# Where the experts' weights become bf16: all eight ahead in memory, or five ahead and three in the fetch

### Which function is being tuned?

```python
q, k, v = rope(x @ Wq + bq), rope(x @ Wk + bk), x @ Wv + bv        # 16 heads of 64
x = layernorm(x + softmax(causal(q k^T / 8)) v @ Wo + bo)
logits = relu(x @ Wr1 + br1) @ Wr2 + br2                            # 8 experts
tg, ti = top_k(softmax(logits), 2); tg = softmax(tg / 2)
out = silu(x @ Ws1 + bs1) @ Ws2 + bs2                               # shared expert, 1024-4096-1024
for e in range(8):
    h = silu(x @ We1[e] + be1[e]) @ We2[e] + be2[e]
    out = out + sum(tg * (ti == e)) * h
y = layernorm(x + out)
```

### What does the change do?

Only experts 0 to 4 (and the shared one) get bf16 copies, in `wxe`. For every piece of a block's weights GpSimd now issues two indirect DMAs: one from `wxe`, which moves something only where the block's expert is one of the five, and, after waiting for its landing, one from the f32 input, converting on the way into the ring, which moves something only where it is one of the other three. A second table of indices, `widl`, is made for it. The pieces are 2 MB instead of 1 MB, so 8 per block instead of 16, and the input is laid out for it. TensorE waits for both DMAs of a piece.

The loads of `wo` and of the router's weights are issued in the first stage, ahead of the first conversion (`wv_sb` has a buffer of its own now). Conversions: the shared expert in the first stage, as before; two experts in attention (at pairs 1 and 4; before, four at 1, 3, 5 and 7); none in the third stage (before, one); three in the fourth (as before), the first of them after `ringB` has the shared expert's second half. The zeros of `xs` are written during attention from a buffer of their own (before, in the first stage, ahead of the load of `bvb`). The third stage loads `ringA` one piece per token tile from the third tile on, instead of all at its start.

```diff
+EARLY = 5
-    din("wr", [NE, 16, 128, 4096])
+    din("wr", [NE, 8, 128, 8192])
...
                 for j in range(1, NCH):
                     wqk_load(j)
+                for k in range(8):
+                    pool.dma_start(out=wo_sb[:, k * D:(k + 1) * D],
+                                   in_=d["wo"][k * 128:(k + 1) * 128, :]).then_inc(wo_ld, 16)
...
                 cast_expert(pool, 0)
...
-                    if j % 2 == 1:
-                        cast_expert(pool, (j + 1) // 2)
-                    if j == 3:
-                        for k in range(8):
-                            pool.dma_start(out=wo_sb[:, k * D:(k + 1) * D],
-                                           in_=d["wo"][k * 128:(k + 1) * 128, :]).then_inc(wo_ld, 16)
...
+                    if j in (1, 4):
+                        cast_expert(pool, (j + 2) // 3)
...
-                cast_expert(pool, 5)
                 pool.wait_ge(bb_ld, 32)
...
-                for c in range(8):
-                    sp.dma_start(out=ringA[:, c * 4096:(c + 1) * 4096], in_=wsh[c]).then_inc(ws_ld[c], 16)
                 for tt in range(NT):
+                    if 2 <= tt < 10:
+                        c = tt - 2
+                        sp.dma_start(out=ringA[:, c * 4096:(c + 1) * 4096], in_=wsh[c // 2][:, (c % 2) * 4096:(c % 2 + 1) * 4096]).then_inc(ws_ld[c], 16)
...
-                cast_expert(pool, 6)
+
+                for c in range(8, 16):
+                    pool.wait_ge(ws_ld[c], 16)
+                cast_expert(pool, 3)
                 pool.wait_ge(pos_rdy, 1)
...
-                cast_expert(pool, 7)
-                cast_expert(pool, 8)
+                cast_expert(pool, 4)
+                cast_expert(pool, 5)
...
-                    for c in range(16):
-                        if c < 8:
-                            pool.wait_ge(h_mm, (96 if b == 0 else 128 + 32 * (b - 1)) + 4 * c + 4)
+                    for c in range(8):
+                        if c < 4:
+                            pool.wait_ge(h_mm, (96 if b == 0 else 128 + 32 * (b - 1)) + 8 * c + 8)
                         elif b == 0:
                             pool.wait_ge(s_mm, 32)
                         else:
-                            pool.wait_ge(y_mm, 16 * (b - 1) + 2 * (c - 7))
+                            pool.wait_ge(y_mm, 16 * (b - 1) + 4 * (c - 3))
+
                         pool.indirect_dma_start(
-                            out=wslot(c), out_offset=None, in_=wex,
-                            in_offset=bass.IndirectOffsetOnAxis(
-                                ap=widx[:, b * 16 + c: b * 16 + c + 1], axis=0),
-                            bounds_check=last_row, oob_is_err=False).then_inc(w_ld[c], 16)
+                            out=wpair(c), out_offset=None, in_=wxe,
+                            in_offset=bass.IndirectOffsetOnAxis(ap=widx[:, b * 8 + c: b * 8 + c + 1], axis=0),
+                            bounds_check=last_early, oob_is_err=False).then_inc(w_ld[c], 16)
+                        pool.wait_ge(w_ld[c], 32 * b + 16)
+                        pool.indirect_dma_start(
+                            out=wpair(c), out_offset=None, in_=wrows,
+                            in_offset=bass.IndirectOffsetOnAxis(ap=widl[:, b * 8 + c: b * 8 + c + 1], axis=0),
+                            bounds_check=last_row,
+                            oob_is_err=False).then_inc(w_ld[c], 16)
...
                         if oc % 4 == 0:
-                            pe.wait_ge(w_ld[c], 16 * (b + 1))
+                            pe.wait_ge(w_ld[c // 2], 32 * (b + 1))
```

More of the change, by code:

```diff
@@ L57, in build_nc @@
     y = nc.dram_tensor("y", [S, D], F32, kind="ExternalOutput").ap()
-    wsh = nc.dram_tensor("wsh", [16, 128, 4096], BF16).ap()
-    wex = nc.dram_tensor("wex", [8 * 16 * 128, 4096], BF16).ap()
-    wexv = wex.rearrange("(e c p) f -> e c p f", e=8, c=16)
+    wrows = d["wr"].rearrange("e c p f -> (e c p) f")
+    wsh = nc.dram_tensor("wsh", [8, 128, 8192], BF16).ap()
+    wxe = nc.dram_tensor("wxe", [EARLY * 8 * 128, 8192], BF16).ap()
+    wxev = wxe.rearrange("(e c p) f -> e c p f", c=8, p=128)
     x2d = nc.dram_tensor("x2d", [S, D], F32).ap()
@@ L78, in build_nc @@
     wr_ld = sem("wr_ld")
-    cast_done = [sem(f"cast_done{e}") for e in range(NE)]
+    cast_done = [sem(f"cast_done{e}") for e in range(EARLY + 1)]
     bq_sb = E(nc.sbuf_tensor("bq_sb", [128, 8], F32))
@@ L93, in build_nc @@
     pos_i = E(nc.sbuf_tensor("pos_i", [128, 32], I32))
-    widx = E(nc.sbuf_tensor("widx", [128, NB * 16], I32))
+    widx = E(nc.sbuf_tensor("widx", [128, NB * 8], I32))
+    widl = E(nc.sbuf_tensor("widl", [128, NB * 8], I32))
     bidx = E(nc.sbuf_tensor("bidx", [128, 2 * NB], I32))
@@ L125, in build_nc, with cast_quarter @@
     CONST_ALL = 16 * len(consts)
+    def cast_quarter(pool, e, q):
+        dst = wsh if e == 0 else wxev[e - 1]
+        pool.dma_start(out=dst[2 * q:2 * q + 2].rearrange("c p (f i) -> p c f i", i=1024),
+                       in_=d["wr"][e][2 * q:2 * q + 2].rearrange("c p (f i) -> p c f i", i=1024)
+                       ).then_inc(cast_done[e], 16)
     def cast_expert(pool, e):
-        dst = wsh if e == 0 else wexv[e - 1]
         for q in range(4):
-            pool.dma_start(out=dst[4 * q:4 * q + 4].rearrange("c p (f i) -> p c f i", i=1024),
-                           in_=d["wr"][e][4 * q:4 * q + 4].rearrange("c p (f i) -> p c f i", i=1024)
-                           ).then_inc(cast_done[e], 16)
+            cast_quarter(pool, e, q)
     pP = [st_A.enter_context(nc.psum_tensor(f"pP{i}", [128, 512], F32)) for i in range(2)]
@@ L213, in build_nc @@
         xst = vbuf
-        wv_sb = wo_sb
+        wv_sb = ph.enter_context(nc.sbuf_tensor("wv_sb", [128, 8 * D], BF16))
         bvb = ph.enter_context(nc.sbuf_tensor("bvb", [128, D], F32))
-        zeros = bvb.bitcast(BF16)
         pX = [ph.enter_context(nc.psum_tensor(f"pX{i}", [128, D], BF16)) for i in range(3)]
@@ L219, in build_nc @@
         x_ld = [sem(f"x_ld{g}") for g in range(4)]
-        zero_rdy = sem("zero_rdy")
-        xs_zero = sem("xs_zero")
         bv_ld = sem("bv_ld")
@@ L234, in _ @@
                     sp.dma_start(out=dst[:, :], in_=src).then_inc(const_ld, 16)
[L235 to L239, removed]
                 sp.dma_start(out=bvb[:, :], in_=d["bv"].broadcast_to([128, D])).then_inc(bv_ld, 16)
@@ L257, in _ @@
                                    in_=d["wv"][k * 128:(k + 1) * 128, :]).then_inc(wv_ld, 16)
-                pool.memset(zeros[:, :], 0.0).then_inc(zero_rdy, 1)
                 pool.memset(ones_bb[:, :], 1.0)
@@ L261, in _ @@
                     wqk_load(j)
+                for k in range(8):
+                    pool.dma_start(out=wo_sb[:, k * D:(k + 1) * D],
+                                   in_=d["wo"][k * 128:(k + 1) * 128, :]).then_inc(wo_ld, 16)
+                for j2 in range(2):
+                    pool.dma_start(out=wr1_sb[:, j2 * 1024:(j2 + 1) * 1024],
+                                   in_=d["wr1r"][j2].rearrange("p k c -> p (k c)")).then_inc(wr_ld, 16)
+                for k2 in range(2):
+                    pool.dma_start(out=wr2_sb[:, k2 * 8:(k2 + 1) * 8],
+                                   in_=d["wr2"][k2 * 128:(k2 + 1) * 128, :]).then_inc(wr_ld, 16)
                 cast_expert(pool, 0)
@@ L338, in build_nc @@
         pC = [ph.enter_context(nc.psum_tensor(f"pC{i}", [128, 512], F32)) for i in range(2)]
+        zeros = ph.enter_context(nc.sbuf_tensor("zeros", [128, D], BF16))
+        zero_rdy = sem("zero_rdy")
+        xs_zero = sem("xs_zero")
         exp_rdy = sem("exp_rdy")
@@ L361, in _ @@
                 for j in range(1, NCH):
-                    if j % 2 == 1:
-                        cast_expert(pool, (j + 1) // 2)
-                    if j == 3:
-                        for k in range(8):
-                            pool.dma_start(out=wo_sb[:, k * D:(k + 1) * D],
-                                           in_=d["wo"][k * 128:(k + 1) * 128, :]).then_inc(wo_ld, 16)
-                        for j2 in range(2):
-                            pool.dma_start(out=wr1_sb[:, j2 * 1024:(j2 + 1) * 1024],
-                                           in_=d["wr1r"][j2].rearrange("p k c -> p (k c)")).then_inc(wr_ld, 16)
+                    if j in (1, 4):
+                        cast_expert(pool, (j + 2) // 3)
                     for i in range(8):
                         rope_pool(pool, 8 * j + i)
-                for k2 in range(2):
-                    pool.dma_start(out=wr2_sb[:, k2 * 8:(k2 + 1) * 8],
-                                   in_=d["wr2"][k2 * 128:(k2 + 1) * 128, :]).then_inc(wr_ld, 16)
+            @blk.sync
+            def _(sp):
+                sp.wait_ge(zero_rdy, 1)
+                xsz = xs.rearrange("(p r) d -> p (r d)", p=128)
+                for c in range(NB * BT // 128):
+                    sp.dma_start(out=xsz[:, c * D:(c + 1) * D], in_=zeros[:, :]).then_inc(xs_zero, 16)
+                sp.wait_ge(xs_zero, 16 * (NB * BT // 128))
```

(48 more changed lines are left out.)

### What did one profiled run look like?

How to read it: one execution, slowest core, us unless ns; L and a number is a source line. 1 busy time by engine, 2 the same in 40 slices (tenths; PEclk the granted TensorE clock), 3 DMA queues, 4 the chain that set the end, 5 groups by cost and what they waited for, 6 DMA issues and landing times. The chain is left out here.

```text
span 3465.8 us, 37912 instructions; the slowest of 8 cores (3394.9 to 3465.8 us)
## 1 busy us (share of the span) xinstructions
PE 2354.3 (68%) x14060; PEld 1367.5 (39%) x14226; DVE 605.7 (17%) x815; ACT 833.0 (24%) x1280; POOL 790.5 (23%) x753
## 2 busy tenths in 40 slices
PE   4487878600021376137359989999999999999960
PEld 2233333200000132013124457676767676767640
DVE  2256565400011330000000000000000000000016
ACT  1056666600000131002011213232323131313122
POOL 5034334100001320120000023232323332333212
PEclk8799999855555688669679999999999999999985
DMA  9999999999999669879995378115258134711138
GB/s 214 146 104 102 103 103 102 114 140 149 103 113 127 147 146 149 141 152 121 119 118 113 131 267 295 32 44 183 86 188 275 31 106 163 237 32 44 32 107 300
DMA packets 141152, 466.20 MB, mean 135 GB/s; under 512 B 46400, under 2 KB 46896, under 8 KB 103856
## 3 DMA queue, kind: packets, MB, share of 16 engines
q0 software_dynamic: 90512, 336.08, 58.5%
q1 hardware_dynamic: 50464, 127.68, 11.8%
HBM read 805.43 MB, written 224.92 MB: 297 GB/s over the span
## 5 line engine op out<-in xcount | busy, mean ns | idle before, releaser
L890 PE MATMUL p<-xT,ringA 128*128 128x256 bf16 x5888 | 652.8, 273 | 33.0 <-ACT h L940 32.5
L910 PE MATMUL p<-ringB,h 128*128 128x512 bf16 x2875 | 639.0, 379 | 3.6
L890 PEld LDWEIGHTS p<-xT,ringA 128*128 128x128 bf16 x5888 | 575.4, 98 | 111.6 <-issue 39.5
L940 ACT ACTIVATE h<-p,b1g 128x256 bf16<-128x256 f32 x736 | 343.6, 473 | 1021.8 <-PE p L890 999.6
L875 PE MATMUL p<-ringB,h 128*128 128x512 bf16 x1004 | 244.3, 405 | 276.8 <-DVE misc L1075 245.2
L910 PEld LDWEIGHTS p<-ringB,h 128*128 128x128 bf16 x2944 | 286.2, 98 | 332.0
L435 ACT ACTIVATE et<-pS,cst 128x1024 bf16<-128x1024 f32 (+1 forms) x320 | 324.0, 1076 | 165.8 <-PE pS L388 131.0
L822 POOL DMA_INDIRECT ringA<-wex,widx x184 | 183.6, 998 | 514.9 <-PE p L890 401.8
L599 PE MATMUL pO<-wo_sb,ctx 128*128 128x512 bf16 x249 | 65.5, 420 | 345.1 <-DMA wr_sb<-wr 314.3
L822 POOL DMA_INDIRECT ringB<-wex,widx x184 | 183.2, 996 | 509.3 <-PE p L910 448.3
L875 PEld LDWEIGHTS p<-ringB,h 128*128 128x128 bf16 x1024 | 104.4, 103 | 415.1 <-issue 309.7
(11 more groups left out here) (139 smaller groups left out, 1440.7 us busy)
## 6 DMA issues: line engine op xcount, KB each, us to landing
wex<-wr POOLq DMA_DIRECT2D x32, 4096.0 KB, 252.5
hs<-misc SPq DMA_DIRECT2D x92, 256.0 KB
wsh<-wr POOLq DMA_DIRECT2D x4, 4096.0 KB, 204.2
xs<-bvb SPq DMA_DIRECT2D x23, 512.0 KB, 34.0
xT<-xs SPq DMA_DIRECT2D x23, 512.0 KB
xres<-x SPq DMA_DIRECT2D x16, 512.0 KB, 11.8
ringA<-wsh SPq DMA_DIRECT2D x8, 1024.0 KB, 119.7
x2d<-x2o SPq DMA_DIRECT2D x16, 512.0 KB, 3.8
```

The source lines that it names most:

```text
L890: mm = pe.matmul(p1[i % 3][:, 0:BT], wslot(c)[:, (oc % 4) * 1024 + k * 128:(oc % 4) * 1024 + k * 128 + 128], xbT[b % 2][:, k * BT:(k + 1) ...
L910: mm = pe.matmul(p2[v % 4][:, :], h[:, kc * BT + t * 128: kc * BT + t * 128 + 128], wslot(c)[:, k8 * 512:(k8 + 1) * 512], start=(kc == 0), ...
L940: act.activation(out=h[:, oc * BT:(oc + 1) * BT], in_=p1[i % 3][:, 0:BT], func=AF.Silu, bias=b1g[b % 2][:, oc:oc + 1]).then_inc(h_rdy, 1)
```

### How fast was the old version?

| | before |
|---|---|
| time, median of 3 runs (lowest to highest) | 3452.5 us (3443.7 to 3671.35) |
| the profiled execution | 3467.35 us, span of its slowest core 3465.8 us |
| TensorE matmul busy | 2354.3 us, 68% |
| matmuls of the blocks, first and second layer (L890, L910) | 652.8 us and 639.0 us |
| DMA issued by GpSimd (q0) | 336.08 MB, 58.5% of 16 engines' span |
| DMA issued by SyncE (q1) | 127.68 MB, 11.8% |
| conversions | 36 of 4096 KB each (bf16 side); the 32 of `wex` take 252.5 us from issue to landing, median |
| HBM read, written | 805.43 MB, 224.92 MB |

### What was expected?

The prediction took the DMA engines to bound the kernel before the blocks and TensorE in them; 3452.5 us less 414 saved plus 190 for converting fetches gave about 3,230 us, range 3,120 to 3,370.

### Did it help?

Faster: a run takes 5.2% less time than it did.

| | before | after |
|---|---|---|
| median (lowest to highest) | 3493.64 us of 4 runs (3443.7 to 3671.35) | 3268.09 us of 4 runs (3262.91 to 3351.48) |
| ratio | | 0.9477, 95% interval 0.9447 to 0.9506 |
| span of the slowest core, profiled | 3465.8 us | 3266.7 us |
| q0 over the span | 336.08 MB, 58.5% | 285.78 MB, 49.6% |
| HBM read, written | 805.43 MB, 224.92 MB | 1476.51 MB, 174.59 MB |

The kernel is 5.2% faster.

The account below looks back on a forecast made before the run.

Parts of the forecast that it names:

- The mechanism named at its head: Before the blocks the DMA engines set the pace; in the 23 blocks TensorE does, 1,338 us, 58 us each.
- The 314 us at the start of the third stage: TensorE's wait for the router's last weights, queued behind conversions; they are there when attention ends, so all 314 us go.
- The gain ahead of the shared expert: Savings before the shared expert's stage: router weights' wait 314 us, bv wait 40, third stage 60; sum 414 us.
- The wait for the load of bv: This load stood behind the zeros; some 40 of its 45.7 us wait go.
- The third stage: It took 270 us for 99 us of matmuls, partly against a conversion no longer there; 60 us taken off.
- The shared expert's stage "left as it is": Three conversions before and after, same scatter between them; its 750 us and 245 us of accumulator waits stay unchanged.
- Converting fetches, 190 us: Three expert changes in the blocks fetch f32, streaming 141 to 187 us; 40 to 85 us each unhidden, 190 in all.
- The bf16 fetches still fit under two blocks.: In the blocks, fetching an expert's bf16 copy stays hidden under two blocks' work; no cost was added.
- The other way named: Eight cores' converting fetches run at half of 103 GB/s, costing some 690 us; about 3,730 us; slower by over 2%: 0.04.

### Why the prediction came out as it did

The forecast was 3,230 us in a range of 3,120 to 3,370; measured were 3268.09 us, with a ratio of 0.9477 (0.9447 to 0.9506). The mechanism named at its head was right for the part ahead of the blocks, where the full DMA engines set the pace. In the blocks TensorE sets it only while the weights are there in time, and after the change it stood 181 us for them. The main cause of the gain is that the conversions of three experts, twelve DMAs of 41 us each or some 490 us of full DMA engines by the 103 GB/s of the kernel before (an estimate), are no longer ahead of the blocks. With the number of conversions cut but the loads of the output projection's and the router's weights left in their old order the kernel took 3275.5 us, ratio 0.946; with the loads in the new order and all eight experts converted it took 3431.9 us, ratio 0.995. Going from five experts ahead to three brought the blocks another 218 us forward on one core, and cost 68 us in them. What the later zeros and the piecewise loading of the ring's first half add was not tried alone. Of the steps:

- **The 314 us at the start of the third stage.** The prediction said that they go because the router's weights are there when attention ends. They went, but the order of the loads was not the reason. With the order alone, the third stage began at 675 us and took until 1217, against 1263 before: the layernorm waited for the rows of x, whose 512 KB loads took 64 us to land beside the same conversions (5.8 us in the changed kernel). A wait on a full resource is a symptom; removing it moves it. With fewer conversions the queue is empty when attention ends, and the old order is as good.
- **The gain ahead of the shared expert.** Three terms, 314, 40 and 60 us, made 414; 475 us were measured on one core. Two were sized too small. The wait for the load of bv was put at 40 us, and attention's first product with V came 54 us earlier (at 138 instead of 193 us). The third stage was put at 60 us, and it fell by 113, from 270 to 157 us (631 to 788), once no conversion ran beside it, with the matmul work unchanged at 98 us.
- **The shared expert's stage "left as it is".** Missed: it grew from 750 to 815 us on one core (744 to 753 and 805 to 816 over all eight). The new layout makes the conversions' packets 15 KB instead of 8, and each 256 KB store and load of the accumulator then took 48 + 28 us instead of 30 + 19. With the conversions' walk alone changed so that the packets are 8 KB again, store and load took 29 + 18 us, the stage 727 to 768 us and the kernel 3200.6 us, ratio 0.928. By the Trainium skill, page "DMA: Bandwidth & Descriptors", section "Queues, rings and completion order", a DMA engine takes turns between its queues packet by packet and finishes a packet before it turns to the next queue. The measured landings agree with that in direction: packets 1.9 times the size, and (48 + 28) / (30 + 19) = 1.55 times the landing time.
- **Converting fetches, 190 us.** The stream of one expert was put at 141 to 187 us; the three on one core took some 133 us each from first issue to last landing, with all transfers together at 146 to 151 GB/s and a DMA share of 0.75. The cost was put at 40 to 85 us each; with these fetches alone taken out the blocks took 117 us less, 39 each, and two more of them cost 68, 34 each. So the low end was right and the 190 that was taken too high. Part of the 117 is the clock, for which the forecast had no term: matmuls were busy for 1,367 us with these fetches and 1,331 without.
- **"The bf16 fetches still fit under two blocks."** This step failed. With no converting fetch left TensorE still waited 100 us for weights. GpSimd waits for the landing of the first DMA of a 2 MB piece before it issues the second, so only one piece is under way: 10.5 to 13 us from one to the next where TensorE uses one in 7, some 90 us for an expert where a block takes 56. Where a new expert came three blocks or more after the one before nothing was lost; the waits stand where it came one or two blocks after. With the second DMA and its wait taken out as well, the blocks lost another 133 us (100 of waits, 33 of matmuls at a lower clock) and took 1298 us, as before the change. The forecast put 3 us a piece on the converting fetches and nothing on the others. What the wait costs is idle DMA engines: at the first two changes of expert their share was 0.43 to 0.74, with 3 to 4 us of standing between pieces, and 0.96 to 1.00 with the single DMA (153 to 249 and 318 to 332 GB/s). The empty second DMA itself takes 1.0 us of GpSimd and lands in 2.1 us. The Trainium skill, page "DMA: Bandwidth & Descriptors", section "Anatomy of one DMA — SWDGE (gpsimd) path", puts a fixed cost of about 2 us on a DMA, mostly the receipt of its last byte. The 2.1 us agree with it in size; what they consist of no run here shows.

So the sum was near because its errors cancelled: 475 - 65 - 251 = 159 us on one core, and about 199 us between the slowest cores, where 224 were forecast: 61 us too little was taken off ahead of the shared expert, 65 us were lost in its stage, and the blocks cost 61 us more than the 190. That is luck, not accuracy. The other way named, converting fetches at half the rate, did not come.

What stays open: the 117 us for the converting fetches and the 133 for the second DMA and its wait were measured in that order, and the converting fetches have the same serial wait; taken out in the other order the two could divide otherwise. That was not tried, and neither was the changed kernel with both mended: 8 KB packets and no wait between the two DMAs.

### What carries over to other kernels?

Where the DMA engines are full for a whole stage, count their work, not the waits: a reordering moved the 314 us wait to other lines and gained 0.5%, taking some 490 us of transfers off the full stretch gained 5%. A wait for landing between two DMAs of one stream slows that stream, here from some 325 to 153 to 249 GB/s, also where one of them is empty; look at the DMA share of the stretch before trusting that a fetch hides. When a layout changes, look at the packets of the big streams too, for the small transfers beside them can take longer, here 1.55 times as long at 1.9 times the packet.

### What did the runs show of the hardware?

- A small transfer beside a converting stream is slowed by the stream's packet size, not only by its bytes: 256 KB stores landed in 29.2, 30.1 and 47.9 us beside packets of 8, 8 and 15 KB, at the same 118 to 122 GB/s in all.
- Converting from f32 within memory ran at 103 GB/s of bf16 side in attention before the change, with the DMA engines full; while converting fetches into the rings ran, each piece waited for, all transfers together made 146 to 151 GB/s at a share of 0.75; plain bf16 into the rings, with several pieces under way, came to 318 to 332 GB/s at 0.96 to 1.00.
- Where TensorE stood between pieces in the blocks the granted clock fell below its upper level (1.00, 2.4 GHz; the lower is 0.50, 1.2 GHz), to a mean of 0.66 in the worst 25 us; over all blocks it was 0.94 instead of 1.00, and the same 9,180 matmuls were busy for 1,367 us instead of 1,297.
